# The search for each row's largest score, in half batches and two PSUM buffers

### What does this kernel compute?

```python
def _causal_attention(Q, K, V):
    scores = jnp.einsum('bhqd,bhkd->bhqk', Q, K) / jnp.sqrt(jnp.asarray(D, Q.dtype))
    scores = jnp.where(causal, scores, jnp.asarray(-jnp.inf, scores.dtype))
    probs = jax.nn.softmax(scores, axis=-1)
    return jnp.einsum('bhqk,bhkd->bhqd', probs, V)
...
x = x + _L0_attn_ref(xn, ...) + _L0_ffn_ref(xn, ...)
```

### What does the change do?

A batch is cut into two half batches. A half takes two banks of the four, and consecutive halves alternate between the two sides; TensorE waits for the maximum of two halves ago. There are 68 halves for a head, and they are put into all slots from five before the head's end to seven before the next one's, instead of every second slot. The products with V stay as they were.

```diff
 def search_batches():
     early, late = range(HALF_GROUPS), range(HALF_GROUPS, GROUPS)
-    rows = lambda groups: [("rows", g, j) for g in groups for j in range(g)]
-    return rows(early) + [("rest", 0, None)] + rows(late) + [("rest", 1, None)] \
-        + [("diag", g, None) for g in range(NB // (2 * TB))]
+    rows = lambda groups: [("rows", g, j, y) for g in groups for j in range(g) for y in (0, 1)]
+    rest = lambda half: [("rest", half, None, y) for y in (0, 1)]
+    return rows(early) + rest(0) + rows(late) + rest(1) + [("diag", g, None, None) for g in range(GROUPS)]
...
-    order = [n for n in (*range(BEGIN_SLOT, NPAIR), *range(END_SLOT)) if in_halves(n - PV_LAG)]
+    order = [*range(BEGIN_SLOT, NPAIR), *range(END_SLOT)]
     return [order[c * len(order) // NBATCH] for c in range(NBATCH)]
...
         def pe_search(pe, base, c):
-            kind, g, j = BATCHES[c]
+            kind, g, j, y = BATCHES[c]
             b = base["buffer"]
-            banks = search_ps
+            banks = search_ps[:, c % 2 * 2:c % 2 * 2 + 2, :]
...
-            if c > 0:
-                pe.wait_ge(search_used, base["chunk"] + c)
+            if c >= 2:
+                pe.wait_ge(search_used, base["chunk"] + (c - 1))
             if kind == "rows":
-                for x in range(TILES):
+                for x in (2 * y, 2 * y + 1):
                     tile = slice(x * D, (x + 1) * D)
-                    mm = nc.tensor.matmul(banks[:, x, :], q_rep[b][tile, g * P:(g + 1) * P],
+                    mm = nc.tensor.matmul(banks[:, x % 2, :], q_rep[b][tile, g * P:(g + 1) * P],
                                           k_rep[b][tile, j * QT:(j + 1) * QT], start=True, stop=True)
...
         def dve_search(dve, base, c):
-            kind, g, j = BATCHES[c]
-            banks = search_ps
+            kind, g, j, y = BATCHES[c]
+            banks = search_ps[:, c % 2 * 2:c % 2 * 2 + 2, :]
             dve.wait_ge(search_ready, base["chunk"] + (c + 1))
             if kind == "rows":
-                ins = nc.vector.reduce_max(row_max[:, g * TB:(g + 1) * TB, j], banks[:, :, :], AX.X)
+                lo = g * TB + 2 * y
+                ins = nc.vector.reduce_max(row_max[:, lo:lo + 2, j], banks, AX.X)
```

More of the change, by code:

```diff
@@ L725 @@
 EARLY_K = T // 2
-LATE_BATCH = BATCHES.index(("rows", HALF_GROUPS, 0))
-DIAG_BATCH = BATCHES.index(("diag", 0, None))
+LATE_BATCH = BATCHES.index(("rows", HALF_GROUPS, 0, 0))
+DIAG_BATCH = BATCHES.index(("diag", 0, None, None))
 BANKS = 2
@@ L901, in pe_search @@
                 pe.wait_ge(late_loaded[b], base["loads"])
-            if c > 0:
-                pe.wait_ge(search_used, base["chunk"] + c)
+            if c >= 2:
+                pe.wait_ge(search_used, base["chunk"] + (c - 1))
             if kind == "rows":
-                for x in range(TILES):
+                for x in (2 * y, 2 * y + 1):
                     tile = slice(x * D, (x + 1) * D)
-                    mm = nc.tensor.matmul(banks[:, x, :], q_rep[b][tile, g * P:(g + 1) * P],
+                    mm = nc.tensor.matmul(banks[:, x % 2, :], q_rep[b][tile, g * P:(g + 1) * P],
                                           k_rep[b][tile, j * QT:(j + 1) * QT], start=True, stop=True)
             elif kind == "rest":
-                for a in range(HALF_GROUPS):
-                    group = g * HALF_GROUPS + a
+                for a in (0, 1):
+                    group = g * HALF_GROUPS + 2 * y + a
                     for x in (2, 3):
-                        tile, bank, col = slice(x * D, (x + 1) * D), 2 * x - 4 + a // 2, a % 2 * 2 * P
-                        mm = nc.tensor.matmul(banks[:, bank, col:col + 2 * P],
+                        tile = slice(x * D, (x + 1) * D)
+                        mm = nc.tensor.matmul(banks[:, x - 2, a * 2 * P:(a + 1) * 2 * P],
                                               q_rep[b][tile, group * P:(group + 1) * P],
@@ L918, in pe_search @@
             else:
[L919 to L932, removed]
+                for x in range(TB):
+                    r, bank, blocks = g * TB + x, x // 2, 1 + x % 2
+                    col, width = x % 2 * P, blocks * P
+                    for h in HALVES:
+                        nc.tensor.matmul(banks[h:h + 2 * D, bank, col:col + width],
+                                         q_sb[b][0:ROWS, r * P + h:r * P + h + 2 * D],
+                                         k_sb[b][0:ROWS, (r + 1) * P - width:(r + 1) * P],
+                                         start=True, stop=False)
+                    for h in HALVES:
+                        mm = nc.tensor.matmul(banks[h:h + 2 * D, bank, col + width - P:col + width],
+                                              keep["ident16"][:, h:h + 2 * D], keep["mask_qk"][:, :],
+                                              start=False, stop=True)
@@ L941, in dve_search @@
             elif kind == "rest":
[L942 to L945, removed]
-            else:
[L947 to L951, removed]
+                lo = (g * HALF_GROUPS + 2 * y) * TB
@@ new lines, in dve_search @@
+                ins = nc.vector.reduce_max(row_max[:, lo:lo + 2 * TB, REST]
+                                           .rearrange("p (a x) -> p x a", a=2)[:, 2:4, :],
+                                           banks.rearrange("p x (a q) -> p x a q", a=2), AX.X)
+            else:
+                lo = g * TB
+                nc.vector.reduce_max(row_max[:, lo:lo + TB:2, DIAG], banks[:, :, 0:P], AX.X)
+                ins = nc.vector.reduce_max(row_max[:, lo + 1:lo + TB:2, DIAG], banks[:, :, P:3 * P], AX.X)
```

### What did one profiled run look like?

The page is one execution under the profiler, slowest core; times in us unless marked ns, Lnnn a source line. Parts: engine busy times, 40 slices in busy tenths (PEclk is TensorE's granted clock), DMA queues, the critical chain, the costliest instruction groups (busy, mean ns, idle before and its releaser), DMA issues.

```text
span 2818.2 us, 54512 instructions
## 1 busy us (share of the span) xinstructions
PE 2577.2 (91%) x19401; PEld 1143.0 (41%) x19424; DVE 1656.0 (59%) x1340; ACT 1552.7 (55%) x2830; POOL 1054.0 (37%) x654
## 2 busy tenths in 40 slices
PE   3899999999996999999999999999999999796785
PEld 1344444444442444444444444444344344342232
DVE  6633443544454676776776766766767667562433
ACT  3422222222224776776776777777677777674341
POOL 1000000000004555654654655556555556453442
PEclk9999999999997999999999999999999999997898
DMA  7211011011006122122122121221221221203443
GB/s 270 94 63 38 25 63 62 12 51 63 31 33 139 36 64 71 38 65 59 44 72 52 45 76 38 59 75 33 64 64 47 65 52 50 54 19 107 150 137 120
DMA packets 168624, 190.34 MB, mean 68 GB/s; under 512 B 94948, under 2 KB 113892, under 8 KB 168372
## 3 DMA queue, kind: packets, MB, share of 16 engines
q1 hardware_dynamic: 163988, 175.02, 21.4%
q10 hardware_dynamic: 4384, 11.82, 1.3%
HBM read 110.91 MB, written 75.76 MB: 66 GB/s over the span
## 4 chain that ended last, share of the span: by engine, by line
PE 54%; issue 6%; ACT 4%; DMA 2%; POOL 2%; DVE 2%; SPq 0%; ACTq 0%; POOLq 0%
PE scores_out L1086 18%; PE scores_out L1115 16%; PE scores_out L1127 9%; PE search L907 5%; ACT probs L1286 3%; PE search L925 2%; PE search L1181 1%; PE scores_out L1091 1%; PE search L930 1%; POOL probs_low L1040 1%; DMA parts<-inverse_scratch 1%; POOL parts L1065 1%; DVE row_max L940 1%; PE scores_out L1109 1%; PE search L914 1%
## 5 line engine op out<-in xcount | busy, mean ns | idle before, releaser
L1286 ACT ACTIVATE probs<-scores_out 128x512 f32<-128x512 f32 (+3 forms) x2304 | 1230.3, 560 | 548.4 <-PE scores_out L1086 332.0
L1040 POOL TENSOR_TENSOR probs_low<-probs 128x1024 f16<-128x1024 f32 (+1 forms) x576 | 957.1, 1663 | 764.8 <-ACT probs L1286 757.6
L940 DVE TENSOR_REDUCE row_max<-search 128x4 f32<-128x2048 f32 x420 | 963.0, 2293 | 340.2 <-PE search L907 340.2
L1086 PE MATMUL scores_out<-q_sb,k_sb 97*64 97x512 f16 (+3 forms) x4608 | 820.9, 373 | 94.7 <-ACT probs L1286 45.2
L1115 PE MATMUL scores_out<-probs,v_sb 128*64 128x512 f32 (+1 forms) x2304 | 614.7, 589 | 0.0
L1086 PEld LDWEIGHTS scores_out<-q_sb,k_sb 97*64 97x64 f16 x4608 | 271.8, 108 | 720.5 <-ACT probs L1286 543.2
L323 PE MATMUL gate_up_ps<-xt_part,gate_up 128*128 128x512 f16 x1536 | 341.4, 381 | 5.2 <-ACT gate L421 3.8
L1127 PE MATMUL scores_out<-probs,v_parts 128*64 128x512 bf16 (+2 forms) x2304 | 344.0, 358 | 0.0
L1021 POOL MEMSET k_sb<- 1x4096 f16 x1 | 3.5, 3506 | 757.2 <-POOLq L58 757.2
L1127 PE MATMUL scores_out<-probs_low,v_parts 128*64 128x512 f16 (+2 forms) x1152 | 230.4, 349 | 9.5 <-POOL probs_low L1040 9.5
L323 PEld LDWEIGHTS gate_up_ps<-xt_part,gate_up 128*128 128x128 bf16 x1536 | 147.7, 98 | 186.6 <-issue 8.7
(11 more groups left out here) (136 smaller groups left out, 1789.8 us busy)
## 6 DMA issues: line engine op xcount, KB each, us to landing
out_scratch<-out_sb SPq DMA_DIRECT2D x120, 256.0 KB
qk_scratch<-qk_part SPq DMA_DIRECT2D x128, 128.0 KB, 2.1
v_scratch<-v_rows SPq DMA_DIRECT2D x32, 512.0 KB, 2.6
v_sb<-v_scratch SPq DMA_DIRECT2D x16, 1024.0 KB, 11.6
parts<-out_scratch SPq DMA_DIRECT2D x32, 512.0 KB
attn_part<-qk_scratch SPq DMA_DIRECT2D x30, 512.0 KB
k_sb<-qk_scratch SPq DMA_DIRECT2D x96, 128.0 KB, 2.5
q_sb<-qk_scratch SPq DMA_DIRECT2D x48, 224.0 KB, 3.7
```

What stands on the lines that cost most here:

```text
L940: ins = nc.vector.reduce_max(row_max[:, g * TB:(g + 1) * TB, j], banks[:, :, :], AX.X)
L1040: nc.gpsimd.tensor_tensor(probs_low[:, buf, 0:width], probs[:, n % NP_BUF, 0:width], probs_high[:, n % NP_BUF, 0:width, 1], ALU.subtract)\
L1086: mm = nc.tensor.matmul(bank[h:h + 2 * D, 0:width], k_sb[s][0:ROWS + 1, j * P + h:j * P + h + 2 * D], q_sb[s][0:ROWS + 1, i * QT + q0:(i + ...
L1286: nc.scalar.activation(probs[:, n % NP_BUF, col:col + width], scores[m % BANKS][:, 0:width], ACT.Exp, scale=EXP_SCALE).then_inc(exp_done, 1)
```

### How long did it take before?

| | before |
|---|---|
| median of the runs | 2829.1 us (2824.6 to 2830.6) |
| the profiled execution | 2820.0 us, span 2818.2 us |
| TensorE matmul busy | 2577.2 us (91%) |
| VectorE busy | 1656.0 us (59%) |
| ScalarE busy | 1552.7 us (55%) |
| GpSimd busy | 1054.0 us (37%) |
| maxima of "rows" batches (L940) | 420 of 2293 ns, 963.0 us |
| granted TensorE clock, mean | 0.972 |

### What was expected?

TensorE was taken to bound the head loop, its search tied to VectorE. Per pair, +0.22 - 0.10 + (0 to 0.10) us, less up to 0.05; +0.10 us taken, 42 us over 420 pairs: 2868 us, 8 in 10 between 2812 and 2915.

### What happened to the run time?

The kernel now needs 3.9% more time.

The changed kernel takes 2936.8 us (2935.3 to 2941.6, 4 runs) against 2827.7 us for the kernel before (2824.6 to 2830.6, 4 runs): a ratio of 1.0389, 95% interval 1.0371 to 1.0407, so 109 us slower. The profiled execution took 2941.6 us, its span is 2939.8 us, and the mean granted TensorE clock is 0.973, against 0.972 before; from 1000 to 2500 us both kernels have 0.99. The clock is not the cause.

The account below looks back on a forecast made before the run.

Parts of the forecast that it names:

- the change removes the first gap: Between scores and search in a pair: two buffers end the half batch's wait for the maximum, -0.10 us a pair.
- a steadier stream: In a pair of slots: the steadier stream closes whatever else of the gaps, an estimate of up to 0.05 us less.
- The second gap: Between search and next scores: not from VectorE, expected again, perhaps twice, 0 to +0.10 us a pair.
- One pass shared by four row tiles: Search in a pair: four 32-row matmuls shared one pass; two and two are two passes, +0.22 us of TensorE.
- 420 pairs at one price: 28 pairs in each of 15 searched heads: +30 to +90 us in all; +0.10 us a pair, or 42 us, taken.
- VectorE, the rest and the diagonal batches: Two half maxima, 2.44 us, fit inside 2.84; rest and diagonal batches keep their columns, spreading them saves about 3 us.
- The other side: Searched heads' pairs: both gaps close, a pair needs 2.81 us, kernel about 2812 us; faster by over 0.2%: chance 0.22.

### Why was the prediction wrong?

The way was right (slower), the size was not: 2868 us was forecast, 8 times in 10 between 2812 and 2915, and 2936.8 us came.

**The main cause.** Cut in two and spread over both slots, each search of four row tiles makes two bursts of 32-row matmuls instead of one. Every burst pays for a pass of 512 columns (0.22 us) however few of the four row groups it fills, and for two changes of the array's shape (about 0.10 us on either side). So a full pair of slots went from 2.84 to 3.28 us, on TensorE, which had no slack there: in the chain of waits its pieces alone fill the pair before (0.34 + 0.86 + 0.43 + 0.67 + 0.22 + 0.33 = 2.85 us). With both halves put back into one slot, and nothing else undone, the kernel took 2822.8 us: the 109 us were gone. With a second pass alone added to that it took 2888.4 us (+66), with a second change of shape alone 2896.2 us (+73), and with the same tiny matmul in the shape of its neighbours 2829.4 us (+7). The two prices together, 66 + 73 = 139 us, are more than the 114 us between 2822.8 and 2936.8 us (111 us, if each is set against the kernel before as measured beside it, 2824.9 and 2827.7 us). Part of that is that the tiny matmuls also stood in the slots beside the diagonal batches, where the changed kernel has no change of shape: pairs of 3.77 us there in place of 3.55. The rest was not taken apart.

**The step that failed: "the change removes the first gap".** The prediction read the 0.10 us between scores and search as the wait for the maximum before, since the profile named VectorE as what ended it and the maximum had ended just then. Two bounds lay close together at that point. Where VectorE really held the search, at the diagonal, the search stood 0.06 us behind the end of the maximum and the pair took 2.80 us; in a full pair it stood 0.11 us behind (1501.81 and 1501.92 us), as TensorE's stream of 2.84 us was the longer one. After the change the search starts 1.6 us after the maximum that it needs and the gap is the same 0.10 us. So the pair did not get 0.10 us back; it got the gap a second time. The sum should have read +0.22 (pass) + 0.10 + 0.10 (the edges of the second burst) = +0.42 us, close to the measured +0.44; it read +0.12 to +0.22, and +0.10 was taken, with an estimate of up to 0.05 us off for a steadier stream that no full pair shows.

**The second gap.** The prediction held that the one behind the search was not VectorE's, as it followed the 256-column search without a named wait, and that it would come "perhaps twice". Right: it came twice. But the 0.21 us that the prediction quoted there is idle time of the weight load, not a loss of TensorE: that search has eight matmuls on two row groups, four passes of 0.11 us, and the scores follow 0.53 us behind its start, so the gap is the same 0.10 us. The transpose of the head's maxima, 0.31 us behind the scores with its input ready 2.6 us earlier, stood in the same trace and should have raised doubt about the first gap.

**One pass shared by four row tiles.** Right: 0.22 us more was forecast, and the kernel with two passes in one burst shows 0.54 us against 0.33. The Trainium skill says it too, in "TensorE: Matmul & The Clock Gate", Part 3: matmuls on different row groups run at the same time. The trace agrees, with four of them in 0.39 us before and two in the same 0.39 us after.

**420 pairs at one price.** Wrong in the other direction: with +0.42 us the same count would have given 176 us. The measured 109 us are 0.26 us for each of 420. In some pairs TensorE had waited before, and the second burst fills that wait. Where the products with V are short, it waited for ScalarE's exponential: such a pair took 2.84 us before and 2.95 us after. It was not the second buffer that gave this back: with both halves in one slot such a pair takes 2.84 us too (maxima at 1690.82 and 1693.66 us), and ScalarE's share of the chain from 1000 to 2500 us is 5.5%, as before, against at most 1.0% in the changed kernel. The idle time of TensorE ahead of scores that the profile gives to no releaser also fell, from 25.4 to 18.4 us between 1000 and 2500 us. How the 76 us between 109 and 420 x 0.44 divide among these was not taken apart.

**VectorE, the rest and the diagonal batches.** The prediction held that two halved maxima fit in the pair, and that the other batches change little. Right in the main. Two maxima of 1.23 us fit in the pair. The diagonal pairs took 3.54 to 3.55 us each before and 3.22 to 3.57 us after. A "rest" batch kept its columns but pays for a second burst too: 0.53 us from the search to the next scores before, twice 0.32 us after (1597.49 to 1597.81 and 1598.70 to 1599.02 us).

**The other side, "both gaps close, since weights for an unblocked search load under the scores" (2812 us).** It fell: with the search unblocked its weights still load 0.31 us after the scores start, not under them. The Trainium skill, in "TensorEngine Tiling (Array Packing)", Tiling Modes, says that a change of tiling mode drains TensorE, while another tile of the same mode doesn't. The runs agree: 0.42 us from scores to scores around a tiny matmul of 32 rows x 128 columns, 0.22 us around one of 128 x 64, and no gap around the diagonal search of 96 x 64. That the gap is a drain is the page's word; the runs show its price and what it hangs on. The two tiny matmuls differ in rows and in columns of their weights. The transpose with 128 rows x 32 columns shows the gap ahead of it too, which points to the columns as enough by themselves (it is also a transpose and in f32, which was not told apart); whether a change of the rows alone would do was not measured.

### What carries over to other kernels?

Where narrow matmuls are packed side by side in the array, the burst is what has a price, not the matmul: keep a burst as full and as rare as the buffers allow, and when a batch must be halved to gain a second buffer, issue the halves back to back. Before crediting a removed wait with the gap in front of an instruction, look for the same gap at places where that wait is long over, or with the same neighbours in another shape. When two loops of a kernel have nearly the same period (here 2.80 and 2.84 us), loosening one of them is worth next to nothing until the other is shorter too. And work that is added where an engine waits for another one costs less than its length, so a price for all pairs needs a look at each kind of pair.

### What did the runs show of the hardware?

A step from weights of 97 rows x 64 columns to weights of 32 x 128 costs TensorE about 0.10 us, and the step back another 0.10 us, at the full granted clock of 0.99 (the 2.4 GHz level); a tiny matmul of 16 columns in the neighbours' shape cost 0.012 us. The profile shows these steps as idle time of the weight load, and puts a name beside it that need not be the cause: from 1000 to 2500 us in the kernel after, by the view of waits (total us, times, longest):

```profile
PEld scores_out L1083 <- issue: 214.5, 853, 3.6
PEld search L907 <- DVE row_max L939: 170.2, 326, 0.6
...
PEld search L907 <- issue: 111.8, 292, 0.6
```

The search's weight load is held 326 times by "VectorE" and 292 times by nothing, and in its timeline both kinds (1524.56 and 1522.83 us) stand the same 0.32 us behind the scores. The transpose of 128 rows x 32 columns in the kernel before stands 0.31 us behind them, with no wait named but 0.23 us of "issue".
